# Causal masks of a transformer block on TensorE: one-head banks masked in VectorE's reduction, two-head banks by narrower matmuls

## Chip, cores and metric

One core of one Trainium2 chip. The metric is the device time of one execution in microseconds, the slowest core's; with one core it is that core's.

## What is computed

A transformer block on x of 4 batches x 1024 tokens x 256 values, in fp32: x + attention(xn) + ffn(xn), with xn the normalised x. Attention has 16 heads of 16 values, rotary positions and a causal mask; the feed-forward part has 16 blocks of 64 hidden units, of which each token uses the 4 that a router rates highest.

```python
q, k = rope(split_heads(x @ Wq.T + bq)), rope(split_heads(x @ Wk.T + bk))
att = jnp.einsum('bhqd,bhkd->bhqk', q, k) / scale
att = jax.nn.softmax(jnp.where(mask, att, -jnp.inf), axis=-1)
y = jnp.einsum('bhqk,bhkd->bhqd', att, v)          # then @ Wo.T + bo
...
mask = the TOPK = 4 of NBLK = 16 blocks with the highest router probability
h = jax.nn.relu(jnp.where(mask[:, :, None], xf @ w1b + b1b, 0.0))
y = jnp.einsum('nib,dib->nd', h, w2b) + b2
```

## The kernel before

**Groups and units.** The 4 batches x 16 heads are done in 16 groups of 4 heads (`GROUPS`, `GH`). Softmax needs the maximum of every row first, so each group's scores are computed twice. Once with queries on the partitions, for the maxima: twelve blocks `MAXU` = (tile of 128 queries, half of the keys, width), whose rows VectorE reduces (`max_unit`, L1571, reduction at L1580). The maxima are then turned (`turn_maxima`), sent through DRAM and placed as extra rows of the queries' stack. The second time with keys on the partitions, for the probabilities: twelve `UNITS` (half of the queries, tile of 128 keys), whose scores ScalarE takes through the exponential (L1118) into `probs`; `pv` (L1375) multiplies them with the values.

**Banks and parts.** TensorE's rows are used as two strips of 64, one head in each, so that matmuls come in pairs that run side by side. A unit up to 256 wide puts two heads side by side into each of its two banks and is done in one part; a wider one has one head in a bank and is done in two parts (`parts`, L62; `MAX_PARTS`). Seven banks are shared by all users.

**The mask.** A unit on the diagonal adds a table of -1e30 above the diagonal onto a square of 128 x 128. That is done by bf16 matmuls into the same bank: identity times triangle, in two steps of 64 rows of contraction, on both strips, so four matmuls a part (`max_unit`, L1295 to 1318, `score`, L1348 to 1373). `tri_halves` and `eye_halves` hold the triangle and the identity, cut into their two halves of 64 rows. In a bank with two heads each mask matmul covers both heads' squares, 256 columns. Of the twelve blocks of `MAXU` eight are on the diagonal, and of the twelve `UNITS` eight: four of each with one head in a bank (384 and 512 wide, two parts), four with two heads (128 and 256 wide, one part).

```python
square = tri_halves[rows, step, None, :].broadcast_to([STRIP, each, P])
last = nc.tensor.matmul(squares[s], eye_halves[rows, step, :], square, start=False, stop=(step == 1),
                        tile_position=(s * STRIP, 0))
```

**The order.** All engines follow one list, `ORDER`, which a planner (`arrange`, from L270 on) writes before the kernel is built. It walks a clock in columns of TensorE at full speed, with a cost for each matmul group (`COST`, and `do_max`, `do_score`), for the read that frees its bank (`READ`, and the numbers in `do_max` and `do_score`), for VectorE's chores (`CHORE`) and for GpSimd's (`POOL`). Between maxima, scores and `pv` it fills in dense work: the projections, values and feed-forward matmuls of this and the next batch, from the list of `group_work(b, g)` (L174), each behind the unit number that stands with it. `may_work` and `work_ready` (L395) say whether the next of them can go; `pull` (L522) takes `hid2`, `ffn2` or `proj2` entries from further down the list when the planner has nothing else. Dense work is done in twins of two entries over both strips (`twin_steps`, matmuls at L1233): `hid2` is the feed-forward's first layer (`w1`), `ffn2` its second, `out2` the output projection of the batch before. GpSimd has its own order from the same planner: rotations and splits for q and k, `xn` (normalised x, L1013) and `gate` (L1006), which multiplies the hidden units by the chosen blocks' gates.

**The choice.** For the batches after the first, VectorE finds the four blocks of each token (`route`, `found`), TensorE turns the table (`chosenT`, L1205), VectorE copies it (L1569), and SyncE sends it to DRAM and back, spread over the partitions (`gates`, L863). SyncE's queue is in order. In `group_work(b, 0)` the work behind a new batch starts with `chosenT`, then `hid2(b, 0, 0)`; `out2(b - 1, 4, 6)` needs the last group's `y`, which goes o_norm to y_scratch (L872) to rope_sb (L883).

## Time and profile before

| | |
|---|---|
| median of 3 runs | 801.75 us (798.91 to 803.65) |
| the profiled execution | 798.72 us, its span 796.9 us |
| TensorE matmuls (PE) busy | 758.0 us, 95% |
| weight loads (PEld) busy | 507.4 us, 64% |
| VectorE (DVE) busy | 564.1 us, 71% |
| ScalarE (ACT) busy | 410.6 us, 52% |
| GpSimd (POOL) busy | 256.6 us, 32% |
| granted TensorE clock, mean | 0.989 |

The span runs from the first to the last instruction of one profiled execution. Busy time of an engine is the union of its instructions; matmuls are pipelined, so PE's busy time says little about how full it is, and the start of one matmul to the start of the next says more. The chain is the work that ended last, followed back from the last instruction; its shares say which engine and line the time hangs on. "Idle before" is the time an engine stood before instructions of a group, with what ended it.

### The profile page before, as it was taken

The numbers are of one execution on the slowest core, as the hardware profiler recorded it, in microseconds if no ns is written. First come the engines' busy times: TensorE is split into PE (matmuls) and PEld (weight loads), VectorE is DVE, ScalarE is ACT, GpSimd is POOL, SyncE is SP. The second block draws the span as 40 slices with busy tenths as digits, with TensorE's granted clock in tenths as the row PEclk, the third lists the DMA queues.
The fourth block names the chain that finished last, engine by engine and source line by source line (L and its number), as shares of the span: only waits on it lengthen the run. The fifth ranks groups of instructions, "written<-read, shape, count | busy, mean of one in ns | idle before, by whom it ended". The sixth has DMA issues, their size and how long they took to land.

```text
span 796.9 us, 18882 instructions
## 1 busy us (share of the span) xinstructions
PE 758.0 (95%) x7467; PEld 507.4 (64%) x7467; DVE 564.1 (71%) x1235; ACT 410.6 (52%) x890; POOL 256.6 (32%) x159
## 2 busy tenths in 40 slices
PE   7989999999989699999999999999999999999998
PEld 3678865555646456666677665756676665677675
DVE  6758858787778568677687777868567677777322
ACT  4404455655563554545455545554656555555573
POOL 3290133664000166751506031935602022011110
PEclk9999999999999799999999999999999999999999
DMA  7982706452251746317071664434254363510012
GB/s 255 300 172 83 175 2 148 172 101 95 61 170 27 153 160 146 151 40 178 5 169 61 118 166 93 128 122 96 81 97 135 67 139 98 135 36 24 5 55 80
DMA packets 60038, 89.66 MB, mean 113 GB/s; under 512 B 13312, under 2 KB 40576, under 8 KB 59952
## 3 DMA queue, kind: packets, MB, share of 16 engines
q1 hardware_dynamic: 59952, 88.46, 42.4%
q8 instruction: 61, 1.00, 0.6%
q14 instruction: 25, 0.20, 0.1%
HBM read 49.81 MB, written 38.63 MB: 111 GB/s over the span
## 4 chain that ended last, share of the span: by engine, by line
PE 85%; DVE 6%; ACT 4%; DMA 2%; issue 2%; SPq 0%; ACTq 0%; DVEq 0%
PE banks L1233 37%; PE o_bank L1385 16%; PE banks L1362 10%; PE banks L1307 9%; PE banks L1371 4%; PE banks L1316 3%; ACT probs L1118 2%; PE banks L1187 2%; DVE row_max L1580 2%; DVE part_max L1580 1%; DMA y_scratch<-o_norm 1%; PE banks L1196 1%; PE banks L1213 1%; ACT hT L1104 1%; DVE max_pcT L1593 1%
## 5 line engine op out<-in xcount | busy, mean ns | idle before, releaser
L1118 ACT ACTIVATE probs<-banks 128x512 f32<-128x512 f32 (+2 forms) x640 | 316.6, 555 | 290.8 <-PE banks L1371 191.0
L1580 DVE TENSOR_REDUCE row_max<-banks 128x1 f32<-128x384 f32 (+3 forms) x384 | 210.4, 596 | 102.0 <-PE banks L1316 101.4
L1580 DVE TENSOR_REDUCE part_max<-banks 128x1 f32<-128x512 f32 x256 | 160.7, 682 | 39.2 <-PE banks L1307 38.1
L1307 PE MATMUL banks<-k_st,q_st 48*128 48x512 f32 (+3 forms) x768 | 175.1, 465 | 8.9 <-issue 2.5
L1362 PE MATMUL banks<-q_st,k_st 50*128 50x512 f32 (+3 forms) x768 | 160.1, 429 | 9.7 <-ACT probs L1118 4.5
L1006 POOL TENSOR_TENSOR hT<-hT,gates 128x512 f32<-128x512 f32 x48 | 55.4, 1159 | 332.8 <-ACT hT L1104 181.7
L1233 PE MATMUL banks<-w_sb,hT 64*128 64x256 f32 x1024 | 139.6, 387 | 0.0
L1385 PE MATMUL o_bank<-probs,v_sb 128*17 128x512 f32 (+3 forms) x1536 | 133.4, 487 | 2.2 <-DVE o_norm L1619 1.1
L1233 PE MATMUL banks<-xnT,w_sb 64*128 64x256 f32 x960 | 129.3, 389 | 3.5 <-ACT hT L1104 1.6
L1307 PEld LDWEIGHTS banks<-k_st,q_st 48*128 48x128 f32 x768 | 79.6, 187 | 54.2 <-issue 27.4
L1233 PEld LDWEIGHTS banks<-xnT,w_sb 64*128 64x128 f32 x960 | 90.7, 186 | 19.7 <-DVE part_max L1580 4.3
L1233 PEld LDWEIGHTS banks<-w_sb,hT 64*128 64x128 f32 x1024 | 99.5, 189 | 5.6 <-issue 0.5
L1362 PEld LDWEIGHTS banks<-q_st,k_st 50*128 50x128 f32 x768 | 76.6, 186 | 39.7 <-issue 13.3
L1385 PEld LDWEIGHTS o_bank<-probs,v_sb 128*17 128x17 f32 x1536 | 40.4, 97 | 86.7 <-issue 60.4
L1104 ACT ACTIVATE hT<-banks,b_sb 128x256 f32<-128x256 f32 x128 | 54.1, 473 | 59.9 <-PE banks L1233 33.2
L1316 PE MATMUL banks<-tri_halves,eye_halves 64*128 64x128 bf16 (+1 forms) x768 | 66.2, 241 | 0.0
L1371 PE MATMUL banks<-eye_halves,tri_halves 64*128 64x128 bf16 (+1 forms) x768 | 65.6, 241 | 0.0
L976 POOL TENSOR_TENSOR rope_sb<-rope_sb,sin_sb 128x1024 f32<-128x1024 f32 x14 | 33.1, 2364 | 92.8 <-DVE rope_sb L1523 92.8
L1612 DVE STREAM_TRANSPOSE o_bank<-o_bank 128x512 f32<-128x512 f32 x31 | 22.6, 729 | 43.6 <-PE o_bank L1385 43.5
L1316 PEld LDWEIGHTS banks<-tri_halves,eye_halves 64*128 64x128 bf16 x768 | 26.1, 96 | 23.6 <-issue 16.3
L1013 POOL TENSOR_SCALAR x_sb<-x_sb,mv,rstd 128x256 f32<-128x256 f32 x24 | 29.1, 1224 | 34.6 <-DVE rstd L1501 34.6
L1233 PE MATMUL banks<-wo_sb,rope_sb 64*128 64x256 f32 x224 | 32.3, 408 | 5.6 <-DMA rope_sb<-y_scratch 5.2
(104 smaller groups left out, 640.5 us busy)
## 6 DMA issues: line engine op xcount, KB each, us to landing
term_scratch<-highs SPq DMA_DIRECT2D x28, 512.0 KB, 3.6
q_st<-term_scratch SPq DMA_DIRECT2D x32, 384.0 KB, 6.3
k_st<-term_scratch SPq DMA_DIRECT2D x32, 384.0 KB, 9.7
y_scratch<-o_norm SPq DMA_DIRECT2D x31, 256.0 KB, 2.9
term_scratch<-rope_sb SPq DMA_DIRECT2D x14, 512.0 KB, 4.4
gates<-gate_scratch SPq DMA_DIRECT2D x24, 256.0 KB, 6.1
acc<-in_x SPq DMA_DIRECT2D x8, 512.0 KB, 3.9
rope_sb<-y_scratch SPq DMA_DIRECT2D x15, 256.0 KB
```

The costliest lines, as they stand in the source:

```text
L976: nc.gpsimd.tensor_tensor(y2, y2, sin_sb[:], ALU.mult).then_inc(rotated, 1)
L1006: nc.gpsimd.tensor_tensor(hT[:, blocks, :], hT[:, blocks, :], gates[:, q % 2, blocks, :], ALU.mult).then_inc(gated, 1)
L1013: nc.gpsimd.tensor_scalar(x_sb[:, t, :], x_sb[:, t, :], mv[:, t, 0:1], rstd[:, t:t + 1], ALU.subtract, ALU.mult).then_inc(xn_ready, 1)
L1104: nc.scalar.activation(hT[:, m, :], filled("hid", b, q, m)[:, 0:QTR], ACT.Relu, bias=b1_sb[:, m:m + 1]).then_inc(s_out, 1)
L1118: nc.scalar.activation(to, heads, ACT.Exp, scale=SCALE).then_inc(s_out, 1)
L1233: last = nc.tensor.matmul(tiles[i][:, 0:moving.shape[-1]], lhsT(rows, k, i), moving, start=not second and k == 0, stop=second and k == las ...
L1307: last = nc.tensor.matmul(pair[s][:, d * w:(d + 1) * w], q_st[rows, at, p * each + d, i * P:(i + 1) * P], k_st[rows, at, p * each + d, c * ...
L1316: last = nc.tensor.matmul(squares[s], eye_halves[rows, step, :], square, start=False, stop=(step == 1), tile_position=(s * STRIP, 0))
L1362: last = nc.tensor.matmul(pair[s][:, d * w:(d + 1) * w], k_st[rows, at, p * each + d, j * P:(j + 1) * P], q_st[rows, at, p * each + d, q0: ...
L1371: last = nc.tensor.matmul(squares[s], tri_halves[rows, step, :], eye, start=False, stop=(step == 1), tile_position=(s * STRIP, 0))
L1385: last = nc.tensor.matmul(o_bank[h * OW:h * OW + VW, q0:HALF], v_sb[:, b % 2, j, g * GH + h, :], probs[:, h, PROBS_AT[u]:PROBS_AT[u] + HAL ...
L1580: nc.vector.tensor_reduce(to, bank, AX.X, ALU.max).then_inc(m_out, 1)
```

## The change

In the maxima, units with one head in a bank get no mask matmuls any more: VectorE's reduction becomes `tensor_tensor_reduce`, which adds the table `tri` (bf16, zero but for its last 128 columns) to the bank, writes the sum back over it and gives the row maximum, from the start value `LOWEST`. Units with two heads in a bank, in the maxima and in the scores, keep four mask matmuls, but each step covers only those 64 columns of a head's square in which its half of the identity is not zero: 128 columns instead of 256. For that the identity has to be the moving operand in the maxima too, and the stationary one is the triangle turned (`tri_back`). One-head units of the scores are masked as before. Two tables more are loaded. The planner's costs follow, and `hid2` of a later batch may no longer be placed before the planner has placed that batch's `chosenT`; in `group_work(b, 0)` `out2(b - 1, 0, 2)` stands behind `hid2(b, 0, 2, 4)` now.

```diff
--- before
+++ after
@@ -73,7 +73,7 @@
 AHEAD = NU * GH + 8
-SWITCH, SWAP = 480, 600
+SWITCH, SWAP, MASK = 480, 600, 430
 V_LEAD, S_LEAD = 2000, 2000
@@ -177,8 +177,8 @@
         if b:
-            w += after(0, [("chosenT", b)] + hid2(b, 0, 0)) + after(4, out2(b - 1, 0, 2))
-            w += after(5, hid2(b, 0, 2, 4)) + after(7, out2(b - 1, 4, 6) + hid2(b, 0, 6))
+            w += after(0, [("chosenT", b)] + hid2(b, 0, 0)) + after(5, hid2(b, 0, 2, 4))
+            w += after(5, out2(b - 1, 0, 2)) + after(7, out2(b - 1, 4, 6) + hid2(b, 0, 6))
         else:
@@ -345,9 +345,9 @@
         heads += each
-        masks = 0 if i > 3 and c == 0 else 2 * P
-        for at in fill_pair(what, (w + masks) * each // PAIR):
-            read(what, at, each // PAIR * 5 * w // 2 + 190)
+        plain = i > 3 and c == 0
+        for at in fill_pair(what, w * each // PAIR + (MASK if each == GH else 0)):
+            read(what, at, each // PAIR * 5 * w // 2 + (190 if plain or each == GH else 310))
         if k in (3, NU - 1) and what[3] == MAX_PARTS[k] - 1:
@@ -360,7 +360,7 @@
         scored += each
-        columns = each // PAIR * (width(k) + (2 * P if diagonal(*UNITS[k]) else 0))
+        columns = each // PAIR * width(k) + (MASK if diagonal(*UNITS[k]) else 0)
         for at in fill_pair(what, columns):
@@ -396,6 +396,8 @@
             return swapped[what[:-1]] <= clock
+        if kind == "hid2" and b and b not in gates:
+            return False
         if kind == "ffn2" and b:
@@ -599,7 +601,7 @@
 def block_kernel(nc, x, wqT, bq, wkT, bk, wvT, bv, woT, bo, rwT, rb, w1T, b1, w2T, b2,
-                 cos_c, sin_c, ident_c, identb_c, tri_halves_c, eye_halves_c, sel_c, wo_last_c, term_scratch, max_scratch, y_scratch, gate_scratch, out):
+                 cos_c, sin_c, ident_c, identb_c, tri_c, tri_halves_c, tri_back_c, eye_halves_c, sel_c, wo_last_c, term_scratch, max_scratch, y_scratch, gate_scratch, out):
     with ExitStack() as ctx:
@@ -628,7 +630,9 @@
         identb = sb("identb", [P, P], BF16)
+        tri = sb("tri", [P, HALF], BF16)
         tri_halves = sb("tri_halves", [P, 2, P], BF16)
+        tri_back = sb("tri_back", [P, 2, P], BF16)
         eye_halves = sb("eye_halves", [P, 2, P], BF16)
@@ -744,6 +748,8 @@
             sp.dma_start(tri_halves[:], tri_halves_c).then_inc(mask_in, 16)
+            sp.dma_start(tri[:], tri_c).then_inc(mask_in, 16)
+            sp.dma_start(tri_back[:], tri_back_c).then_inc(mask_in, 16)
             sp.dma_start(eye_halves[:], eye_halves_c).then_inc(mask_in, 16)
@@ -1292,13 +1298,26 @@
+            def mask_squares(squares, table):
+
+                each = squares[0].shape[1]
+                for step in range(2):
+                    columns = slice(0, P) if each == 1 else slice(step * STRIP, (step + 1) * STRIP)
+                    for s in range(PAIR):
+                        rows = slice(s * STRIP, (s + 1) * STRIP)
+                        eye = eye_halves[rows, step, None, columns]
+                        last = nc.tensor.matmul(squares[s][:, :, columns], table[rows, step, :],
+                                                eye.broadcast_to([STRIP, each, columns.stop - columns.start]), start=False,
+                                                stop=(step == 1), tile_position=(s * STRIP, 0))
+                return last
+
             def max_unit(n, k, p):
                 i, c, w = MAXU[k]
-                mask = i // 4 == c
+                mask = i // 4 == c and MAX_PARTS[k] == 1
                 each = GH // MAX_PARTS[k] // PAIR
@@ -1308,13 +1327,7 @@
                 if mask:
-                    squares = [bank[:, 0:each * w].rearrange("p (d w) -> p d w", w=w)[:, :, w - P:] for bank in pair]
-                    for step in range(2):
-                        for s in range(PAIR):
-                            rows = slice(s * STRIP, (s + 1) * STRIP)
-                            square = tri_halves[rows, step, None, :].broadcast_to([STRIP, each, P])
-                            last = nc.tensor.matmul(squares[s], eye_halves[rows, step, :], square, start=False, stop=(step == 1),
-                                                    tile_position=(s * STRIP, 0))
+                    last = mask_squares([bank[:, 0:each * w].rearrange("p (d w) -> p d w", w=w)[:, :, w - P:] for bank in pair], tri_back)
                 last.then_inc(m_fill, PAIR)
@@ -1363,13 +1376,7 @@
                 if mask:
-                    squares = [bank[:, 0:each * w].rearrange("p (d w) -> p d w", w=w)[:, :, 0:P] for bank in pair]
-                    for step in range(2):
-                        for s in range(PAIR):
-                            rows = slice(s * STRIP, (s + 1) * STRIP)
-                            eye = eye_halves[rows, step, None, :].broadcast_to([STRIP, each, P])
-                            last = nc.tensor.matmul(squares[s], tri_halves[rows, step, :], eye, start=False,
-                                                    stop=(step == 1), tile_position=(s * STRIP, 0))
+                    last = mask_squares([bank[:, 0:each * w].rearrange("p (d w) -> p d w", w=w)[:, :, 0:P] for bank in pair], tri_halves)
                 last.then_inc(s_fill, PAIR)
@@ -1422,7 +1429,7 @@
                 if what == ("chosenT", 0):
-                    pe.wait_ge(mask_in, 64)
+                    pe.wait_ge(mask_in, 96)
                 if what == ("hid", 0, 0, 0):
@@ -1576,6 +1583,11 @@
                     heads = slice(p * each + s, (p + 1) * each, PAIR)
+                    if half == c and MAX_PARTS[k] == 2:
+                        h = p * each + s
+                        nc.vector.tensor_tensor_reduce(bank[:, 0], bank[:, 0], tri[:, HALF - w:HALF], 1.0, LOWEST, ALU.add, ALU.max,
+                                                       row_max[:, n % 2, half, h, at:at + 1]).then_inc(m_out, 1)
+                        continue
                     to = part_max[:, heads, at] if half and c == 0 else row_max[:, n % 2, half, heads, at]
@@ -1692,7 +1704,7 @@
             turn_halves(0, 3)
-            dve.wait_ge(mask_in, 64)
+            dve.wait_ge(mask_in, 96)
             for what in STEPS:
@@ -1737,7 +1749,7 @@
     return {"cos": cos, "sin": sin, "ident": eye, "identb": eye.astype(bf), 
-            "tri_halves": strips(tri[:, HALF - P:]).astype(bf), "eye_halves": strips(eye).astype(bf),
+            "tri": tri.astype(bf), "tri_halves": strips(tri[:, HALF - P:]).astype(bf), "tri_back": strips(tri[:, HALF - P:].T).astype(bf), "eye_halves": strips(eye).astype(bf),
             "sel": sel.astype(bf)}
```

## Rows read from the trace of the kernel before

**Rows 1.** The page: busy times, and the chain's shares by engine

```profile
PE 758.0 (95%) x7467; PEld 507.4 (64%) x7467; DVE 564.1 (71%) x1235; ACT 410.6 (52%) x890; POOL 256.6 (32%) x159
...
PE 85%; DVE 6%; ACT 4%; DMA 2%; issue 2%; SPq 0%; ACTq 0%; DVEq 0%
```

**Rows 2.** The chain of waits, whole span: shares by line

```profile
by line: PE banks L1233 37.0%; PE o_bank L1385 16.0%; PE banks L1362 10.1%; PE banks L1307 9.3%; PE banks L1371 3.5%; PE banks L1316 3.5%; ACT probs L1118 2.2%; issue 1.9%; PE banks L1187 1.8%; DVE row_max L1580 1.6%; DVE part_max L1580 1.4
```

**Rows 3.** Window 46:751: length; PE, PEld, DVE, ACT, POOL busy; clock; DMA

```profile
46.00:751.00 705.00, 675.88 (x6880) 454.10 (x6880) 522.55 (x1108) 365.46 (x790) 234.20 (x142) 0.99 0.41 105
```

**Rows 4.** Timeline of PE: start, duration, line, tiles, shapes, count

```profile
301.62 0.64 PE L1307 MATMUL banks<-k_st,q_st 48*128 48x512 f32 x2
...
302.17 0.36 PE L1362 MATMUL banks<-q_st,k_st 50*128 50x256 f32 x1
...
309.09 0.29 PE L1316 MATMUL banks<-tri_halves,eye_halves 64*128 64x128 bf16 x4
309.21 1.08 PE L1233 MATMUL banks<-w_sb,hT 64*128 64x256 f32 x8
...
311.90 0.42 PE L1316 MATMUL banks<-tri_halves,eye_halves 64*128 64x256 bf16 x4
312.13 1.05 PE L1233 MATMUL banks<-w_sb,hT 64*128 64x256 f32 x8
312.81 0.61 PE L1307 MATMUL banks<-k_st,q_st 48*128 48x512 f32 x2
313.24 0.42 PE L1362 MATMUL banks<-q_st,k_st 50*128 50x512 f32 x2
```

**Rows 5.** Lines, shapes apart: busy us, mean ns | idle before

```profile
L1307 PEld LDWEIGHTS banks<-k_st,q_st 48*128 48x128 f32 x768 | 79.6, 187 | 54.2 <-issue 27.4 <-DVE part_max L1580 7.4 <-ACT probs L1118 6.8
...
L1316 PE MATMUL banks<-tri_halves,eye_halves 64*128 64x128 bf16 x512 | 39.7, 224 | 0.0
...
L1316 PE MATMUL banks<-tri_halves,eye_halves 64*128 64x256 bf16 x256 | 26.5, 275 | 0.0
...
L1316 PEld LDWEIGHTS banks<-tri_halves,eye_halves 64*128 64x128 bf16 x768 | 26.1, 96 | 23.6 <-issue 16.3
```

**Rows 6.** VectorE's lines: two of the page, three with shapes kept apart

```profile
L1580 DVE TENSOR_REDUCE row_max<-banks 128x1 f32<-128x384 f32 (+3 forms) x384 | 210.4, 596 | 102.0 <-PE banks L1316 101.4
L1580 DVE TENSOR_REDUCE part_max<-banks 128x1 f32<-128x512 f32 x256 | 160.7, 682 | 39.2 <-PE banks L1307 38.1
...
L1580 DVE TENSOR_REDUCE row_max<-banks 128x2 f32<-128x256 f32 x64 | 24.2, 421 | 17.6 <-PE banks L1316 17.5
...
L1615 DVE TENSOR_TENSOR o_bank<-o_bank,recip 128x256 f32<-128x256 f32 x31 | 13.4, 432 | 1.1
...
L1555 DVE MATCH_VALUE_LOAD marked<-top,logits 128x8 f32 x32 | 2.8, 87 | 0.1
```

**Rows 7.** Waits of PE: total us, times, longest

```profile
PE banks L1233 <- DMA rope_sb<-y_scratch: 5.2, 1, 5.2
```

**Rows 8.** Timeline 180:280, and stretch 262:275 by engines (columns as rows 3)

```profile
200.51 1.13 PE L1233 MATMUL banks<-xnT,w_sb 64*128 64x256 f32 x8
...
251.42 0.61 PE L1205 MATMUL banks<-identb,chosen 128*16 128x128 bf16 x8
...
258.35 0.41 SPq L872 DMA_DIRECT2D y_scratch<-o_norm  x1
...
272.53 2.08 PE L1233 MATMUL banks<-wo_sb,rope_sb 64*128 64x256 f32 x8 [5.22 <-DMA rope_sb<-y_scratch]
...
275.28 2.28 POOL L1006 TENSOR_TENSOR hT<-hT,gates 128x512 f32<-128x512 f32 x2 [87.59 <-DMA gates<-gate_scratch]
...
262.00:275.00 13.00, 6.78 (x32) 3.65 (x30) 7.39 (x15) 6.04 (x12) 0.00 (x0) 0.65 0.70 148
```

**Rows 9.** Timeline 24:50 and DMA totals of 0:50

```profile
45.79 0.50 PE L1307 MATMUL banks<-k_st,q_st 48*128 48x512 f32 x2 [2.54 <-issue]
...
DMA packets 9334, 13.08 MB, mean 262 GB/s; under 512 B 1728, under 2 KB 7488, under 8 KB 9332
```

## The prediction

> **What bounds the kernel now.** I read the page first. TensorE's matmuls (PE) are busy for 95% of the span, and the chain of work that ended last lies on PE for 85% of its length, on VectorE (DVE) for 6% and on ScalarE (ACT) for 4% [rows 1]. A busy PE alone would say little; that the chain stays on it says that an instruction taken from PE's stream shortens the kernel, as long as nothing else becomes late. The chain by line then tells what the masks are worth: the mask matmuls of the maxima (L1316) and of the scores (L1371) hold 3.5% each, 7.0% of 796.9 us = 55.8 us [rows 2]. Third, the stretches: from 46 to 751 us, where all attention work lies, PE is busy for 675.9 of 705 us and DVE for 522.6, a load of 0.74 [rows 3]. Last, the timeline, for what one block of mask matmuls costs in PE's order.
>
> **One-head banks of the maxima lose their masks.** Eight of the twelve blocks in `MAXU` lie on the diagonal; four of them (384 or 512 wide) are done in two parts with one head in each bank. A part has 2 steps x 2 strips = 4 mask matmuls, so 4 x 2 x 16 groups = 128 blocks, 512 matmuls, as the list of lines says [rows 5]. A block costs what it delays the next matmul: 309.09 to 309.21, 0.12 us [rows 4]. (The 224 ns of one matmul overlap and would overstate it.) 128 x 0.12 = **-15.4 us**. A second reading: a 512-wide unit with its mask runs from 301.62 to the next matmul at 302.17, 0.55; one without from 312.81 to 313.24, 0.43; again 0.12 [rows 4]. Bounds 0.06 (half of it was covering the next fp32 weight load) and 0.15 (a quarter more: the ends of these readings are good to some 0.03): -7.7 to -19.2.
>
> **Two-head banks get narrow masks.** In a two-head bank a mask matmul now has 256 columns. The change gives each step only the 64 columns a head in which its half of the identity is not zero, so 128. For the maxima this also swaps the operands (the triangle becomes stationary, hence the turned table). There are 64 such blocks in the maxima (256 matmuls [rows 5]) and, by the same widths of `UNITS`, 64 in the scores. A wide block takes 311.90 to 312.13, 0.23 us; a block with 128 columns is the 0.12 above [rows 4]. 2 x 64 x 0.11 = **-14.1 us** (bounds -7.7 at 0.06 a block, -14.7 at 0.115). One-head masks of the scores stay as they are: nothing.
> Check against the chain: by these lengths all masks of today cost 2 x (128 x 0.12 + 64 x 0.23) = 60.2 us, the chain gives them 55.8 [rows 2], a factor 0.93. So the two terms together are 0.93 x 29.5 = **-27.4 us**.
>
> **What follows a narrow mask.** Eight fp32 matmuls take 1.08 us behind a narrow block (309.21) and 1.05 behind a wide one (312.13) [rows 4]: their first weight load had less cover. 128 blocks x 0.03 = **+3.8 us** (0 to 7).
>
> **VectorE.** 256 reductions, 128 of 512 and 128 of 384 columns, become one instruction that adds a bf16 table, writes the sum back over the bank and gives the maximum. Nothing in this trace is that instruction. Nearest: a reduction of 256 columns takes 421 ns and a tensor-tensor of 256 with its result in the bank 432 [rows 6], so the stream itself should cost +11. The maximum is a second result; the nearest short extra instruction takes 87 ns [rows 6]. Bounds +10 and +100 ns (the doubled stream is a rival below); I take +50, in the middle, which is also what the diff's planner charges (310 for 190, 120 columns at 2.4 GHz): 12.8 us more of DVE. The reductions hold 1.6% + 1.4% of the chain, 23.9 us, for 210.4 + 160.7 = 371.1 us busy [rows 2, 6], 6.4%: **+0.8 us** (0.2 to 1.6).
> The Trainium skill ("VectorE: DVE Perf Modes", "Two Vector instructions with no wait between them") says that an op which also writes out its accumulator is two instructions, the second an accumulator read; no row here shows it. If the read costs what the match load does, 87 + 11 ns, the term would be +1.6.
>
> **DVE's thinner cover.** DVE's load goes from 0.74 to (522.6 + 12.8) / (705 - 24) = 0.79, its slack from 0.26 to 0.21. If what the chain spends on these reductions grows as the slack shrinks, 23.9 us become 29: **+5 us** (0 to 15). What is late next is thus a bank of the maxima. ACT is busy for 365.5 of 705 us [rows 3]: its cover stays.
>
> **First-layer blocks behind the turned choice.** Today the planner may pull `hid2` of a new batch ahead of `chosenT`: from 195.16 to 205.81 us PE runs two such blocks of batch 1, four groups of eight matmuls of 1.1 us, of which one stands here, while its choice is turned only at 251.42 [rows 8]. Their gate is then queued on GpSimd, which stands 87.6 us until 275.28 with batch 2's x_sb behind it [rows 8]; nobody waits for that, so freeing POOL is worth nothing here. But those 4.4 us of PE work are missing later: behind the choice PE runs dry at 267.3 and waits 5.22 us for y_scratch's way to rope_sb (stored 258.35, used 272.53), and its granted clock in 262:275 is 0.65 [rows 8]. The change moves both blocks behind the choice, in front of that wait: **-4.4 us** (-8 with the clock that is then kept, +4 if PE runs dry in the other place). On the SP queue nothing moves: the same transfers in the same order. `out2` of the older batch goes from behind the fifth to behind the sixth unit, after two blocks of ready work: 0; if that cover fails, it is again this 5 us.
>
> **The start.** Two more tables, 128 + 64 KB, go ahead of the weights on a DMA system that moves 262 GB/s and is full, and PE waits 2.54 us for the first stack at 45.79 [rows 9]: 192 KB at that rate, **+0.7 us** (to 1.7 with two issues of 0.5 us).
>
> **Sum.** The profiled execution took 798.7 us (span 796.9 and 1.8 around it): 798.7 - 27.4 + 3.8 + 0.8 + 5.0 - 4.4 + 0.7 = 777.2. The median of the runs shown is 3.0 above this execution, so **780 us**, -2.7%. All kind ends together give 762, all unkind ones about 810.
>
> **Rivals.**
> *A, slower: the fused instruction streams at half rate.* Between 256 and 512 columns a reduction grows by 682 - 421 = 261 ns [rows 6], so half rate adds 0.52 us at 512 and 0.39 at 384: 128 x 0.91 = 117 us of DVE, a load of 0.94. If DVE alone set the pace, the stretch would need 640 us, less than PE's, and the kernel 780; by the rule of slack above (0.26 to 0.06) the 23.9 us grow by 80, 860. In between: 820. It decides from about +0.25 us an instruction, where the added waits eat the gain. For it: two inputs, a written stream and a running maximum at once. Against: the tensor-tensor at 432 already has two inputs and a written bank at full rate. The Trainium skill ("DVE: opcode table, instruction layouts, handler registers and perf-mode slots", "6. Datapath and trigger behaviour") has programs that send a result back to an earlier stage lose cycles, the built-in scan half its rate, while a stage that reads its own last result does not; no row here tells which this is. Chance 0.12.
> *B, same: the planner's new order opens other waits.* Every length in the planner changes, so the order is another everywhere. Two more stalls like that of 262:275, 5.2 us idle and some 2 at half clock, and the old one kept: 780 + 4.4 + 14 = 798. For it: the other two choices meet the same loads of y. Against: in the whole execution PE waits for a y load once [rows 7]. Chance 0.12.
> *C, faster by less: weight loads take the masks' place.* Then each removed or narrowed block gives 0.06: -15.4 instead of -27.4, 792. For it: an fp32 weight load takes 187 ns against a mask's 96 [rows 5]. Against: the 0.12 between a unit with and without a mask. The Trainium skill ("TensorE: Matmul & The Clock Gate", "LDWEIGHTS (loading the stationary operand)") makes a load of 128 columns 107 ns; with each step that long the narrow form would give only 0.23 - 0.21, 2.6 us in all. By that rule the trace disagrees: two steps with their loads take 0.12 together. Chance 0.14.
>
> **Chances and range.** Forecast 0.62, C 0.14, B 0.12, A 0.12. A measurement here tells 0.5%, 4 us. Faster: forecast, C and a few of B, 0.78; same 0.10; slower, A, 0.12. The range takes in C, B and the forecast's own bounds and leaves out A and the joint ends: 766 to 800.
>
> **What would show it.** L1316's one-head form gone and its rest at 128 columns; L1371's two-head form too; PE's chain shorter by about 27 us at those lines; the new DVE instruction at 0.69 to 0.79 us for 512 columns (1.2 would be A); DVE busy about 577 us; the maxima's DVE line near 29 us of the chain (far more is A or an order that fits worse); GpSimd's long wait for gates gone; PE's wait for rope_sb near 1 us and no dip of the clock at batch 1 (dips elsewhere are B); the first maxima near 46.5 us. The prediction is wrong if the masks' time comes back as idle PE, or if PE's remaining matmuls stand further apart than now.

## The result, and the profile after

The change made the kernel slower by 0.6%: 807.3 us median of 19 runs (801.2 to 818.4) against 802.1 for the kernel before, measured beside it; ratio 1.0064, 95% interval 1.0044 to 1.0084. The forecast was 780 us, range 766 to 800. Two of the 19 runs (814.9 and 818.4 us), and one each of e5 and e14 below, fell in a slower state and are left out of all ratios and of the table (without them the median of after is 806.5).

The page of after, span and shares, answers to [rows 1]:

```profile
span 801.9 us, 18116 instructions
...
PE 754.8 (94%) x6955; PEld 503.5 (63%) x6955; DVE 572.9 (71%) x1491; ACT 412.1 (51%) x890; POOL 256.7 (32%) x159
...
PE 79%; DVE 7%; ACT 6%; DMA 4%; issue 3%; SPq 1%; ACTq 0%; DVEq 0%
```

The 512 mask matmuls are gone, but PE is busy for only 3.2 us less, and of the chain's 85% PE has kept 79; the rest went to ACT, DMA, DVE and issue. The chain by line (as [rows 2]), then window 46:751 (as [rows 3]):

```profile
by line: PE banks L1239 35.2%; PE o_bank L1392 16.1%; PE banks L1375 10.4%; PE banks L1326 8.5%; ACT probs L1124 4.6%; PE banks L1309 3.4%; issue 2.6%; DMA y_scratch<-o_norm 2.2%; PE banks L1193 1.8%; DVE banks L1588 1.5%; DVE row_max L1592
```

```profile
46.00:751.00 705.00, 667.63 (x6309) 446.55 (x6310) 528.66 (x1356) 364.24 (x784) 234.19 (x142) 0.96 0.40 105
```

All masks (L1309) hold 3.4% of 801.9 = 27.3 us, where L1316 and L1371 held 55.8: the saving of 28.5 us is there. Against it ACT's `probs` went from 2.2% to 4.6% of the chain, and the granted clock of this window from 0.99 to 0.96. The lines by shape (as [rows 5] and [rows 6]):

```profile
L1588 DVE CUSTOM_DVE_ANT_0 banks<-banks,tri 128x512 f32<-128x512 f32 x128 | 85.2, 718 | 21.1 <-PE banks L1326 20.8
L1588 DVE CUSTOM_DVE_ANT_0 banks<-banks,tri 128x384 f32<-128x384 f32 x128 | 68.8, 585 | 27.0 <-PE banks L1326 26.4
...
L1588 DVE DVE_READ_ACCUMULATOR2_ANT row_max<- 128x1 f32 x256 | 36.2, 141 | 0.0
L1592 DVE TENSOR_REDUCE row_max<-banks 128x2 f32<-128x256 f32 x64 | 24.0, 417 | 13.7 <-PE banks L1309 13.6
```

```profile
L1309 PE MATMUL banks<-eye_halves,tri_halves 64*128 64x128 bf16 x768 | 59.4, 224 | 0.0
...
L1309 PE MATMUL banks<-eye_halves,tri_back 64*128 64x128 bf16 x256 | 20.2, 225 | 0.0
```

The fused operation is two instructions, of 718 (or 585) ns and a read of 141 ns; no 256-column mask is left. PE's waits (as [rows 7]):

```profile
PE banks L1375 <- ACT probs L1124: 6.8, 17, 0.8
PE banks L1239 <- DMA rope_sb<-y_scratch: 6.7, 2, 3.6
PE banks L1326 <- DVE row_max L1588: 5.0, 6, 1.7
PE banks L1375 <- DVE part_max L1592: 3.9, 3, 2.1
```

PE waits for y's way to `rope_sb` twice, not once. Last, PE's timeline around the turned choice of batch 1 (as [rows 8]) and the stretches of 25 us there:

```profile
222.28 0.79 PE L1326 MATMUL banks<-k_st,q_st 48*128 48x512 f32 x2 [0.26 <-ACT probs L1124]
223.34 0.80 PE L1375 MATMUL banks<-q_st,k_st 50*128 50x512 f32 x2 [0.28 <-ACT probs L1124]
224.98 0.80 PE L1375 MATMUL banks<-q_st,k_st 50*128 50x512 f32 x2 [0.84 <-ACT probs L1124]
225.70 6.41 PE L1392 MATMUL o_bank<-probs,v_sb 128*17 128x512 f32 x32
...
238.72 1.02 PE L1211 MATMUL banks<-identb,chosen 128*16 128x128 bf16 x8
...
243.83 1.08 PE L1239 MATMUL banks<-xnT,w_sb 64*128 64x256 f32 x8
...
278.06 1.14 PE L1239 MATMUL banks<-wo_sb,rope_sb 64*128 64x256 f32 x8 [3.60 <-DMA rope_sb<-y_scratch]
```

```profile
205.00:230.00 25.00, 20.70 (x154) 10.46 (x156) 22.50 (x89) 13.49 (x32) 4.58 (x4) 0.75 0.67 179
230.00:255.00 25.00, 23.09 (x242) 13.72 (x236) 14.10 (x32) 13.52 (x30) 5.18 (x5) 0.90 0.02 6
255.00:280.00 25.00, 17.94 (x114) 13.10 (x113) 17.23 (x46) 7.34 (x14) 0.00 (x0) 0.78 0.57 111
...
216.00:218.00 2.00, 1.51 (x12) 1.11 (x12) 1.81 (x14) 1.75 (x4) 0.00 (x0) 0.93 1.05 193
218.00:220.00 2.00, 2.00 (x12) 1.39 (x8) 1.71 (x6) 1.55 (x7) 0.00 (x0) 0.50 1.05 188
```

With `hid2` held back, PE has from 219 us to the turned choice at 238.72 only scores, maxima and `pv` to do, pair by pair as ACT empties the banks. The clock has fallen just ahead of that: the last two rows show 0.93 and then 0.50, the lower of its two levels. Before the fall PE had six short waits for ACT and DVE between 206 and 218 us, of 0.16 to 0.73 us; but the kernel before has such waits as well (0.33, 0.67 and 0.62 us between 209 and 215 us) and keeps 1.00, so this doesn't show what lowers the clock. At the lower level two score matmuls take 0.80 us instead of 0.50. The 32 of `o_bank` take 6.41 us; they took 2.35 at 212.10, so more than the clock slows them. The wait that the blocks were to fill is still 3.60 us long.

**What the clock takes.** Span times the mean granted clock is what the kernel would take at full clock if all of it went with the clock; the rest is a bound on what the clock took. Before: 796.9 x 0.989 = 788.1, rest 8.8. After: 801.9 x 0.966 = 774.6, rest 27.3. At full clock the change would be 13.5 us ahead; 18.5 us go to the clock. The clock has three digits and a span is one execution: differences of this product are good to some 4 us. It is called the **clocked span** below. Over all runs of a kernel the means of the product are 778.1 for after and 788 for before (as measured beside the experiments), with median clocks of 0.966 and 0.985: 10 us ahead at full clock, some 14 us to the clock.

### The profile page after: what moved, and what is told of

The parts are those of the page before. It is cut to its first block, busy times and chain, and to the rows that moved or that the text cites. A ratio compares the mean times of both kernels' runs of the same rounds, so it can differ in the third digit from the quotient of the medians.

```text
span 801.9 us, 18116 instructions
## 1 busy us (share of the span) xinstructions
PE 754.8 (94%) x6955; PEld 503.5 (63%) x6955; DVE 572.9 (71%) x1491; ACT 412.1 (51%) x890; POOL 256.7 (32%) x159
## 4 chain that ended last, share of the span: by engine, by line
PE 79%; DVE 7%; ACT 6%; DMA 4%; issue 3%; SPq 1%; ACTq 0%; DVEq 0%
PE banks L1239 35%; PE o_bank L1392 16%; PE banks L1375 10%; PE banks L1326 8%; ACT probs L1124 5%; PE banks L1309 3%; DMA y_scratch<-o_norm 2%; PE banks L1193 2%; DVE banks L1588 1%; DVE row_max L1592 1%; DMA rope_sb<-y_scratch 1%; DVE part_max L1592 1%; PE banks L1202 1%; PE banks L1219 1%; DVE max_pcT L1605 1%
## 5 line engine op out<-in xcount | busy, mean ns | idle before, releaser
L1326 PE MATMUL banks<-k_st,q_st 48*128 48x512 f32 (+3 forms) x768 | 178.9, 475 | 11.0 <-DVE row_max L1588 5.0
L1588 DVE CUSTOM_DVE_ANT_0 banks<-banks,tri 128x512 f32<-128x512 f32 (+1 forms) x256 | 153.3, 651 | 48.2 <-PE banks L1326 47.2
L1392 PE MATMUL o_bank<-probs,v_sb 128*17 128x512 f32 (+3 forms) x1536 | 138.8, 503 | 0.0
L1239 PE MATMUL banks<-xnT,w_sb 64*128 64x256 f32 x960 | 132.8, 392 | 3.6 <-issue 1.0
L1375 PEld LDWEIGHTS banks<-q_st,k_st 50*128 50x128 f32 x768 | 79.2, 191 | 58.8 <-ACT probs L1124 21.0
L1239 PEld LDWEIGHTS banks<-w_sb,hT 64*128 64x128 f32 x1024 | 102.0, 190 | 6.8 <-issue 1.3
L1239 PEld LDWEIGHTS banks<-xnT,w_sb 64*128 64x128 f32 x960 | 92.6, 188 | 17.8 <-DVE part_max L1592 4.8
L1592 DVE TENSOR_REDUCE row_max<-banks 128x2 f32<-128x256 f32 (+1 forms) x128 | 64.9, 551 | 24.1 <-PE banks L1309 23.2
L1309 PE MATMUL banks<-eye_halves,tri_halves 64*128 64x128 bf16 x768 | 59.4, 224 | 0.0
L1239 PE MATMUL banks<-wo_sb,rope_sb 64*128 64x256 f32 x224 | 36.4, 449 | 7.0 <-DMA rope_sb<-y_scratch 6.7
L1309 PEld LDWEIGHTS banks<-eye_halves,tri_halves 64*128 64x128 bf16 x768 | 26.1, 96 | 20.2 <-issue 13.6
```

Source lines behind the costliest of these rows:

```text
L1239: last = nc.tensor.matmul(tiles[i][:, 0:moving.shape[-1]], lhsT(rows, k, i), moving, start=not second and k == 0, stop=second and k == las ...
L1309: last = nc.tensor.matmul(squares[s][:, :, columns], table[rows, step, :], eye.broadcast_to([STRIP, each, columns.stop - columns.start]), ...
L1326: last = nc.tensor.matmul(pair[s][:, d * w:(d + 1) * w], q_st[rows, at, p * each + d, i * P:(i + 1) * P], k_st[rows, at, p * each + d, c * ...
L1375: last = nc.tensor.matmul(pair[s][:, d * w:(d + 1) * w], k_st[rows, at, p * each + d, j * P:(j + 1) * P], q_st[rows, at, p * each + d, q0: ...
L1392: last = nc.tensor.matmul(o_bank[h * OW:h * OW + VW, q0:HALF], v_sb[:, b % 2, j, g * GH + h, :], probs[:, h, PROBS_AT[u]:PROBS_AT[u] + HAL ...
L1588: nc.vector.tensor_tensor_reduce(bank[:, 0], bank[:, 0], tri[:, HALF - w:HALF], 1.0, LOWEST, ALU.add, ALU.max, row_max[:, n % 2, half, h, ...
```

## The experiments

Three theories. **T1**: the new instructions gain, the new order of the work loses it (1a by the rule that holds `hid2` back, 1b by the planner's costs). **T2**: the mask matmuls kept the granted clock up; without them it falls in any order. **T3**: the fused instruction is too slow. Ratios are to the kernel before, run beside each; half an interval is about 0.003, 2.5 us. 1% is 8 us. The clock and the clocked span in the table are those of the one profiled execution; where an argument rests on the clock, the median over the runs is given beside it.

| run | instructions | order | us | ratio (95%) | clock | clocked span |
|---|---|---|---|---|---|---|
| before | old | before | 801 | 1 | 0.989 | 788.1 |
| after | new | after | 806.5 | 1.0064 (1.0044 to 1.0084) | 0.966 | 774.6 |
| e1 | new | before | 791.6 | 0.9888 (0.9854 to 0.9923) | 0.974 | 770.3 |
| e2 | old | after | 814.4 | 1.0166 (1.0141 to 1.0191) | 0.975 | 793.1 |
| e3 | new, plain reduction | after | 807.0 | 1.0077 (1.0050 to 1.0103) | 0.964 | 778.6 |
| e4 | new | after, `out2` back | 800.2 | 1.0005 (0.9974 to 1.0035) | 0.968 | 771.4 |
| e5 | new | before + rule | 794.9 | 0.9896 (0.9829 to 0.9964) | 0.972 | 774.7 |
| e6 | new | as e4, no rule, gates behind choice | 800.1 | 0.9972 (0.9941 to 1.0003) | 0.972 | 773.6 |
| e7 | narrow masks alone | before | 797.7 | 0.9934 (0.9908 to 0.9961) | 0.985 | 785.6 |
| e8 | narrow + fused, no mask left out | before | 799.2 | 0.9956 (0.9927 to 0.9984) | 0.983 | 783.8 |
| e9 | one-head part alone | before | 794.7 | 0.9914 (0.9889 to 0.9940) | 0.985 | 782.4 |
| e10 | new | before + both maxima's costs | 805.1 | 1.0042 (1.0016 to 1.0069) | 0.966 | 776.0 |
| e11 | new | before + scores' cost | 796.2 | 0.9932 (0.9909 to 0.9954) | 0.983 | 775.1 |
| e12 | new | before, gates behind choice | 790.9 | 0.9875 (0.9853 to 0.9898) | 0.976 | 770.1 |
| e13 | new | before + maxima's cost on PE | 794.3 | 0.9926 (0.9899 to 0.9954) | 0.981 | 777.3 |
| e14 | new | before + maxima's cost on DVE | 801.5 | 1.0007 (0.9980 to 1.0034) | 0.968 | 775.6 |
| e15 | new | after, maxima's costs back | 802.8 | 1.0022 (1.0007 to 1.0036) | 0.970 | 777.0 |
| e16 | new | before, control 320 | 807.1 | 1.0080 (1.0052 to 1.0108) | 0.968 | 782.0 |
| e17 | new | before, control 192 | 789.5 | 0.9850 (0.9813 to 0.9888) | 0.985 | 776.2 |
| e18 | old | control 320 | 816.3 | 1.0163 (1.0135 to 1.0190) | 0.983 | 797.3 |

### Instructions or order: e1 to e3

e1 is after with the whole planner of before (all hunks of the diff between lines 76 and 400 taken back), e2 is before with the planner of after. In e3 one-head banks are reduced plainly:

```diff
-                    if half == c and MAX_PARTS[k] == 2:
-                        h = p * each + s
-                        nc.vector.tensor_tensor_reduce(bank[:, 0], bank[:, 0], tri[:, HALF - w:HALF], 1.0, LOWEST, ALU.add, ALU.max,
-                                                       row_max[:, n % 2, half, h, at:at + 1]).then_inc(m_out, 1)
-                        continue
```

e3 leaves the masks of the one-head maxima out of the computation altogether.

e1: 

> The changed kernel's instructions (fused maximum, narrow masks, two more tables), issued in the order that the planner of before writes. Theory 1 (the new order leaves TensorE without dense work ahead of the turned choice, since hid2 of the next batch may no longer go there): the masks' saving shows, 775 to 785 us, the clock as before the change, about 0.99. Theory 2 (the mask matmuls were what kept the granted clock up while TensorE waited for banks; without them it falls in any order): about 800 us and a clock near 0.97. Theory 3 (the fused instruction holds banks longer and costs what the masks gave): about 800 us with the clock at 0.99 and more waits for VectorE.

e2: 

> The kernel of before with all its mask matmuls and plain reductions, issued in the order that the changed planner writes. Theory 1: slower than before by what the order costs, 820 to 830 us, with the clock down at 0.96 to 0.97. Theory 2: the masks are there, so the clock stays at 0.99 and the time at about 802. Theory 3: about 802.

e3: 

> The changed kernel with a plain reduction in the one-head banks of the maxima: their squares above the diagonal are left unmasked, the maxima may come out larger. It takes 33 ns off each of 256 instructions (718 against 685 ns at 512 columns) and the accumulator reads of 141 ns. Theories 1 and 2: within 4 us of the changed kernel, 803 to 808. Theory 3: 780 to 790.

The new instructions gain 1.1% in the old order and the new order costs 1.8% on top (1.0064 - 0.9888, 14 us); the old instructions lose 1.7% by it (13 us). So the order costs the same with either set, and the part of T1 that speaks of the order holds. The rest of it missed: T1 expected 775 to 785 us and a clock of 0.99 for e1 and 820 to 830 for e2, T2 about 800 and 802. Both came out in between, which neither theory alone explains. e3 is no faster than after, T3 falls. Its line by shapes prices the fused instruction, 550 for 384 columns against 585 and 683 against 718, +35 ns:

```profile
L1587 DVE TENSOR_REDUCE row_max<-banks 128x1 f32<-128x512 f32 x128 | 80.9, 683 | 23.8 <-PE banks L1326 23.3
L1587 DVE TENSOR_REDUCE row_max<-banks 128x1 f32<-128x384 f32 x128 | 64.6, 550 | 29.7 <-PE banks L1326 29.0
```

The stretches of e1 there, to be held against those of after:

```profile
205.00:230.00 25.00, 21.28 (x180) 12.13 (x180) 20.29 (x68) 15.81 (x38) 0.00 (x0) 0.86 0.63 162
230.00:255.00 25.00, 23.17 (x230) 12.80 (x224) 19.13 (x68) 12.38 (x32) 0.00 (x0) 0.86 0.08 23
255.00:280.00 25.00, 19.79 (x150) 12.85 (x152) 16.26 (x41) 9.92 (x20) 3.38 (x3) 0.86 0.71 142
```

Where after loses against e1 can be located, since both have the same 6,955 matmuls: counting the columns that these have moved since the start (a sum over each trace), after is 3.9 us ahead of e1 at e1's 185 us, 5.3 behind at 269, 2.1 behind at 461, 11.2 behind at 534 and 11.0 at the end. So there are two places, 9 us each: around the turned choice of batch 1, and the same part of batch 2. In the second the moved projection stands (after, PE's timeline):

```profile
463.19 1.14 PE L1239 MATMUL banks<-wo_sb,rope_sb 64*128 64x256 f32 x8
463.97 0.58 PE L1375 MATMUL banks<-q_st,k_st 50*128 50x512 f32 x2
467.68 2.08 PE L1239 MATMUL banks<-wo_sb,rope_sb 64*128 64x256 f32 x8 [3.13 <-DMA rope_sb<-y_scratch]
```

Its y was asked for at 463.18 on the SP queue and PE stands for it 3.13 us; behind that the same eight matmuls take 2.08 us instead of 1.14, at the lower clock level, and the row below, 455 to 475, has a clock of 0.83. e1 has nothing like it there:

```profile
455.00:475.00 20.00, 16.38 (x122) 12.63 (x120) 12.16 (x29) 8.29 (x16) 3.76 (x4) 0.83 0.78 150
```

```profile
455.00:475.00 20.00, 19.53 (x164) 12.40 (x160) 14.70 (x31) 9.57 (x20) 6.91 (x5) 1.00 0.65 159
```

(The first row is after's, the second e1's.)

### The rule and the moved projection: e4, e5, e6, e12

e4 is after with `out2` back behind the fifth unit; e5 is e1 with the rule alone; e6 is e4 without the rule, a gate of a batch whose choice is not turned yet being queued on GpSimd only behind that choice; e12 is e1 with gates queued like that. The hunk of e4 and e6, then that of e6 and e12:

```diff
-            w += after(0, [("chosenT", b)] + hid2(b, 0, 0)) + after(5, hid2(b, 0, 2, 4))
-            w += after(5, out2(b - 1, 0, 2)) + after(7, out2(b - 1, 4, 6) + hid2(b, 0, 6))
+            w += after(0, [("chosenT", b)] + hid2(b, 0, 0)) + after(4, out2(b - 1, 0, 2))
+            w += after(5, hid2(b, 0, 2, 4)) + after(7, out2(b - 1, 4, 6) + hid2(b, 0, 6))
```

```diff
-        if kind == "hid2" and b:
-            pool_work(max(ready["scalar"], gates.get(b, 0)), ("gate", b, what[2], what[3] // 2))
+        if kind == "hid2" and b and b not in gates:
+            waiting.append(("gate", b, what[2], what[3] // 2))
+        elif kind == "hid2" and b:
+            pool_work(max(ready["scalar"], gates[b]), ("gate", b, what[2], what[3] // 2))
...
             gates[what[1]] = ready["vector"] + GATES
+            pool_work(gates[what[1]], *waiting)
+            waiting.clear()
```

e4: 

> The changed kernel with out2(b - 1, 0, 2) again behind the fifth unit, ahead of hid2(b, 0, 2, 4); the rule that hid2 waits for the choice stays. Theory 1: the rule is what costs, so 803 to 811 us; out2 is the only dense work that may then go earlier, which gives at most its own two blocks. Theories 2 and 3: no difference, 807.

e5: 

> The changed kernel's instructions in the order of the planner of before (old costs, out2 in its old place), with the one rule added that hid2 of a new batch waits for its turned choice. Theory 1a (the rule is what makes the new order slow): 800 to 808 us, against 791.6 for the same instructions without the rule. Theory 1b (the new costs make the order slow, not the rule): 788 to 795.

e6: 

> The changed kernel with the new costs, out2 in its old place, and hid2 free to go ahead of the choice again; only its gate on GpSimd is queued behind the choice, so that GpSimd does not stand at it. Theory 1a: TensorE has its dense work back ahead of the choice: 780 to 790 us, clock 0.975 or more. Theory 1b: no better than with the rule, 798 to 803. Theory 2 (the clock falls for want of mask matmuls in any order): not under 790, clock 0.97.

e12: 

> The new instructions, the costs of before and the projection in its old place, the first-layer blocks free to go ahead of the turned choice, and their gates queued on GpSimd behind it, so that no gate stands waiting in front of the blends. If GpSimd's wait for the turned choice holds up nothing that TensorE waits for, this is 790 to 793, as the order of before; if it does, it is 785 to 789. Slower than 795 would say that the gates, queued later, come too late for the second layer.

Moving `out2` costs 0.6% (after against e4). Yet e4 still waits for y at both places, at the first one for longer than after; what the move changed is not one wait but the whole order around it. PE's timeline of e4:

```profile
279.24 2.08 PE L1239 MATMUL banks<-wo_sb,rope_sb 64*128 64x256 f32 x8 [7.43 <-DMA rope_sb<-y_scratch]
466.96 1.93 PE L1239 MATMUL banks<-wo_sb,rope_sb 64*128 64x256 f32 x8 [3.65 <-DMA rope_sb<-y_scratch]
```

The rule is worth nothing that can be told: e5 against e1 +0.1% (half intervals of 0.35 and 0.7%), e4 against e6 +0.3%. Nor does it shorten the wait that it was to fill. In e5, where nothing else of the planner is new, PE waits for y longer than the 4.2 us of e1:

```profile
276.87 2.08 PE L1239 MATMUL banks<-wo_sb,rope_sb 64*128 64x256 f32 x8 [8.75 <-DMA rope_sb<-y_scratch]
```

The gates queued behind the choice neither help nor hurt (e12 against e1 -0.1%): GpSimd's long wait costs nothing that can be told. e6 would have been 780 to 790 us by 1a and is 800.1. 1a is not the main cause.

### The planner's costs: e10, e11, e13 to e18

e10 and e11 are e1 with the new costs of the maxima or of the scores alone, e13 and e14 split e10's edit, and e15 takes it back from after. e16 to e18 are controls, prices that mean nothing (no one-head maximum has a mask now). The hunks of e13, of e14, and of e16 and e18 (in e17 it is `3 * P // 2`):

```diff
-        masks = 0 if i > 3 and c == 0 else 2 * P
-        for at in fill_pair(what, (w + masks) * each // PAIR):
+        for at in fill_pair(what, w * each // PAIR + (MASK if each == GH else 0)):
```

```diff
-            read(what, at, each // PAIR * 5 * w // 2 + 190)
+            read(what, at, each // PAIR * 5 * w // 2 + (190 if plain or each == GH else 310))
```

```diff
-        masks = 0 if i > 3 and c == 0 else 2 * P
+        masks = 0 if i > 3 and c == 0 else 5 * P // 2
```

e10: 

> The new instructions in an order in which the planner has the new cost of the maxima alone (no rule, the projection in its old place). The new costs together cost about 3 to 8 us over 791.6. If the maxima's cost (170 columns less of TensorE for each one-head pair, 120 ns more of VectorE) makes the bad order, this is 795 to 800; if the scores' cost does, it is within 2 us of 791.6.

e11: 

> The mirror of the run before: the new instructions in an order in which the planner has the new cost of the scores' masks alone (430 for a pair instead of 256 or 512). If the scores' cost makes the bad order this is 795 to 800, if the maxima's does it is within 2 us of 791.6. If both stay within 2 us of 791.6, the costs do harm only together with the rule.

e13: 

> The new instructions in the order of the old planner, in which only TensorE's price for the maxima is new (a one-head pair costs its own columns, without 256 for masks). If the harm is in TensorE's price, this is 800 to 806; if it is in VectorE's it is within 3 us of 791.6.

e14: 

> The mirror: only VectorE's price for the maxima is new (310 instead of 190 for each bank that the fused instruction reads, where the trace gives 33 ns more). If the harm is in VectorE's price, this is 800 to 806; if in TensorE's, within 3 us of 791.6. If both halves are near 792 the harm takes both, and if both are near 800 any new price does it.

e15: 

> The kernel after with the maxima's two prices taken back to those of before; the scores' price, the rule and the moved projection stay new. If the maxima's prices bring the 13.5 us also here, it is 793 to 797; if rule and move do their harm with any prices (about 5 and 7 us), it is 800 to 804.

e16: 

> A control: the new instructions in the order of the old planner with a price that means nothing, 320 columns of masks for a pair of maxima instead of 256. The order of the instructions changes on every engine by as much as in the other runs. If the costs do harm by what they say, this is within 3 us of 791.6. If any shift of the hand-tuned order does harm, it is 797 to 805.

e17: 

> A second control: the new instructions, the old planner, 192 columns of masks for a pair of maxima instead of 256, a step towards the true price, which is 0 for a one-head pair. If almost any redrawn order loses what the tuned one had, this is 795 to 803. If the prices do harm or good by how true they are, it is below 791.6.

e18: 

> The old instructions, masks and all, in the first control's order (320 columns instead of 256). If the order of before is a favourable one for any instructions, this is 811 to 817, as the other redrawn order with these instructions (814.4). If the control order is bad only for the new instructions, for instance because their VectorE or TensorE work comes to other lengths, it is 800 to 806.

Against e1 the maxima's costs add 1.5% (their half on DVE alone 1.2%, on PE 0.4%), the scores' cost 0.4%. (A difference of 0.4% lies at the edge of the intervals.) The 1.5% looked like a culprit, 310 for a read that takes 35 ns more, until the other two runs: after with the maxima's costs taken back is still 1.3% above e1, so the rest of the new planner does nearly as much harm without them and the shares do not add up; and the meaningless 320 adds 1.9%, more than any true part. With the old instructions it adds 1.6% (e18), as the planner of after did (e2). The other control, 192, is the fastest of all, 0.4% below e1, which the intervals don't tell apart, where 795 to 803 us had been expected if almost any new order loses; but the price that is true for a one-head pair, 0 (e13), is 0.4% above e1, so truth of the price is not what orders these runs. T1b therefore holds in another form than it was put: **no one edit is at fault; most orders tried are worse than the one of before.** Under the new instructions thirteen orders ran; e1's is matched only by e5, e12 and e17, e11 and e13 are 0.4% above it, and the other seven 0.8 to 1.9%.

T2 has to be asked in one and the same order. Three orders ran with both sets of instructions (clock: median over the runs; clocked span: mean over the runs):

| order | runs | clock, old and new | clocked span, old and new | time, new against old |
|---|---|---|---|---|
| before | before, e1 | 0.985, 0.976 | 787.7, 772.0 | -1.1% |
| after | e2, after | 0.978, 0.966 | 794.5, 778.1 | -1.0% |
| control 320 | e18, e16 | 0.980, 0.972 | 797.7, 782.5 | -0.8% |

(The last column is good to some 0.4%.) In each order the new instructions take 15 to 16 us off the clocked span, near the 17.1 of the forecast, but only 7 to 9 us off the time, and the clock is 0.008 to 0.012 lower. So the clock falls with the new instructions in every order in which that was measured, and the order of after takes another 0.007 to 0.010: instructions and order have about half each of the fall from 0.985 to 0.966. This is T2 as far as it was tested. It does not say that the mask matmuls themselves held the clock up; what stands in their place may as well be what lowers it. The level isn't fixed by the instructions: e17 has no one-head mask in the maxima either and keeps 0.984 (median), e13 0.981, e11 only 0.974 (its profiled execution, with 0.983, was its fastest). The old instructions did not run in e17's order. From 205 to 280 us e17 has the higher level for two stretches and PE's wait for y 3.22 us, where e16 waits 7.66:

```profile
205.00:230.00 25.00, 21.31 (x208) 12.23 (x204) 21.02 (x66) 15.52 (x36) 0.00 (x0) 1.00 0.59 153
230.00:255.00 25.00, 21.45 (x236) 12.87 (x230) 19.90 (x72) 12.40 (x32) 0.00 (x0) 1.00 0.11 34
255.00:280.00 25.00, 20.20 (x160) 13.13 (x158) 14.52 (x37) 9.98 (x20) 6.55 (x6) 0.86 0.76 162
```

```profile
280.30 2.08 PE L1237 MATMUL banks<-wo_sb,rope_sb 64*128 64x256 f32 x8 [7.66 <-DMA rope_sb<-y_scratch]
```

Yet e17's busy share in these rows (21.31 and 21.45 of 25) is no higher than in e1's at 0.86, so the busy share of such a stretch doesn't tell its clock. Nor is either mask saving by itself enough: in the order of before the median clock is 0.985 with the one (e7), 0.983 with the other (e9) and 0.976 with both (e1).

### The parts in the order of before: e7, e8, e9

e7 keeps the one-head masks and the plain reduction; e8 keeps the masks but uses the fused instruction, so that the triangle is added twice; e9 has the one-head part alone, with two-head masks over all columns. The hunk of e7 and e8, then that of e9:

```diff
-                mask = i // 4 == c and MAX_PARTS[k] == 1
+                mask = i // 4 == c
```

```diff
-                    columns = slice(0, P) if each == 1 else slice(step * STRIP, (step + 1) * STRIP)
+                    columns = slice(0, P)
```

e7: 

> The order of before; two-head banks get the narrow masks, one-head banks of the maxima keep their mask matmuls and the plain reduction. Path terms as forecast (128 blocks x 0.11 us, of which some is lost to the next weight load): 788 to 792 us if the clock stays at 0.989. Theory 2: the clock falls to 0.98 and 794 to 799 are left.

e8: 

> The order of before; narrow masks as in the change, one-head banks of the maxima are masked twice, by their matmuls and by the fused instruction, so against the kernel with narrow masks alone only VectorE's instruction differs. Theory 3: 10 us or more slower than that kernel. Otherwise 0 to 3 us slower (33 ns x 256 = 8.4 us of VectorE, a tenth of it on the path), the clock as in that kernel.

e9: 

> The order of the kernel before; the one-head maxima lose their masks and take the fused instruction with its table, the squares of the two-head banks keep wide mask matmuls. If the parts add up, it is the full set of instructions in that order (791.6) plus the 4.1 us that the narrow masks alone gave, so 795 to 796, with a granted clock between 0.975 and 0.98. If the maxima's masks mattered only through the granted clock it is nearer 799.

Narrow masks alone give 0.7% (5.3 us); 788 to 792 us had been expected at an unchanged clock, and the clock did stay (median 0.985, as before), so the two-head part itself is worth less than forecast. The fused instruction costs 0.2% (1.8 us), which is inside the intervals; taking away the 128 blocks then gives 0.7% (e1 against e8, 5.4 us). The clocked span of that last step falls by 13.5 us (13.0 by the means of all runs), close to the 14.3 of the forecast. The chains of e8 and of e1 show where the rest of it went:

```profile
by line: PE banks L1237 37.1%; PE o_bank L1390 16.2%; PE banks L1373 10.3%; PE banks L1324 9.1%; PE banks L1307 5.4%; issue 2.1%; ACT probs L1122 2.1%; PE banks L1191 1.8%; DVE part_max L1590 1.4%; DMA y_scratch<-o_norm 1.3%; DVE max_pcT L1
by line: PE banks L1237 36.1%; PE o_bank L1390 17.0%; PE banks L1373 10.5%; PE banks L1324 9.1%; PE banks L1307 3.6%; ACT probs L1122 3.0%; issue 2.4%; PE banks L1191 2.0%; DVE banks L1586 1.8%; DVE part_max L1590 1.4%; DMA y_scratch<-o_nor
```

The masks (L1307) fall by 14.6 us and the dense matmuls' share (L1237) by 10.3, with the same dense work. Against that `probs` rises by 7.0 us (2.1% to 3.0%), `o_bank` by 5.3 with the same work, and the fused reduction stands at 1.8%, where in e8 it is below 1.3%. So without these masks the chain goes over ACT and DVE in places where it had gone over PE, and time on them comes in for part of the time saved.

The one-head part alone (e9) gives 0.9% (6.9 us). Added to e7's 5.3 us that would be 12.2 for both, and e1 gives 9.0; the intervals are too wide to call this a loss.

## Why the prediction was wrong

- **The masks' 27.4 us.** As an amount of chain this was right: 28.5. As time it was not: in the order of before all new instructions together give 9.0 us (e1), where the forecast's terms without the order's, -27.4 + 3.8 + 0.8 + 5.0 + 0.7, make -17.1. The clocked span of e1 lies 17.8 below that of before. By the means of all runs it is 15.7 below, so most of the missing 8 us is the clock, 0.976 for 0.985 (medians), and it is missing in all three orders that ran with both sets. The step that failed is not written as one: the sum took every microsecond of mask chain as time, with the clock of before and with the waits for ACT as they were; the only place at which it thought of the clock is the -8 of the first-layer blocks.
- **Two-head masks, -13.1 of it, and the +3.8 behind them.** Together -9.3, measured 5.3 (e7) at an unchanged clock, so this term was too large by nearly half; 2 us when the masks are narrowed last (e1 against e9), inside the intervals. The +3.8 was not tried by itself.
- **The fused instruction.** +50 ns taken, +35 found; DVE busy 572.9 for 576.9. By the Trainium skill ("VectorE: DVE Perf Modes", "Two Vector instructions with no wait between them") an accumulated result is a second instruction: the trace agrees, the read is there 256 times at 141 ns. The time per fused instruction and the +8.8 us of DVE's busy time show that it mostly runs beside the next one. Rival A is refuted.
- **DVE's cover, +5 with +0.8.** e8 against e7 gives +1.8 for the instruction, inside the intervals. Of the chain these reductions hold 33 us in e1 and 32 in after, for 24 before and the forecast's 29 (summed over the whole chain of each trace). PE's waits for the maxima's reduction, all lines summed over the view of the waits, come to 12.7 us in after and 11.8 in e1 against 8.1 before, so the sign was right.
- **`hid2` behind the turned choice, -4.4: failed.** The blocks did move behind the choice at 238.72, but did not fill the wait, which is there with 3.60 us. The values matmuls (`wv_sb`) moved up in their stead, and from 219 us to the choice PE had no dense work left: the short waits for `probs` and 0.75 of clock from 205 to 230. The forecast priced the place that they go to, and the one that they leave only as "+4 if PE runs dry". Tried alone (e5), the rule gives nothing that can be told, and the wait is 8.75 us.
- **`out2` behind the sixth unit, 0: failed.** 0.6%, about 5 us, by e4. It named the price if the cover failed (5 us) and gave it no weight.
- **ACT: "its cover stays": failed.** Its busy time did stay (364.2 for 365.5), its share of the chain doubled; in e1, in the order of before, it went from 2.2% to 3.0%. A load says how much work there is, not whether PE has something else to do while it is done.
- **Rival B was the right kind, 0.12, and too small.** It said two more stalls, +18.4 us on the forecast, "same". The order costs 14 us against e1; the 8 us that e1 itself misses are not B's, they are there in the order of before. It failed where it counted stalls behind y alone; the 3 us at 467 is one of them, but around the choice of batch 1 short waits for `probs` and a lower clock did as much. Its "against" (PE waits for y once in the execution) was a fact about one order, taken as one about the kernel.
- **GpSimd's freeing worth nothing**: right (e12), though its long wait is shorter and not gone (45.8 us in after for 87.6). **Start +0.7**: not seen, the first maxima start at 45.51, where it was 45.79 [rows 9]. **Rival C**: the 13 us of clocked span that the 128 one-head blocks give are 0.10 a block, which speaks against its 0.06; the 5.3 us of the 128 narrowed ones are 0.04 a block, so for these C is not refuted and nearer than the forecast's 0.11.

**What stays open.** Which relation in the order of before keeps PE fed and the clock up isn't found: no single edit, rule or move explains it, and the busy share of a stretch doesn't predict its clock. Why the clock is lower with the new instructions in three orders, though it stays with either half of them in the order of before, isn't found either. Whether the clock falls because of the short waits, or both have a common cause, was not tried by itself; that would need filling work in PE's gaps with the order unchanged. The clocked span assumes that all work goes with the clock, which it doesn't where PE waits.

e17 beats both kernels, 0.985 of before and 2.1% below after. It came from a control, so it is a lucky draw among orders; e12 (0.9875) and e1 (0.9888) can't be told from it.

## What to carry to other kernels

When a kernel's order comes out of a planner, test an edit of its costs apart from the edit of the instructions, and put beside it one or two prices that mean nothing: here these controls moved the time by -0.4% and +1.9%, the second more than the saving itself, and without them the maxima's costs would have stood as the cause. Run the old and the new instructions in each order, too: only that shows which share of a fallen clock belongs to which. Before crediting the removal of work on a busy engine, look at what it does while it waits for its suppliers, at the place that moved work leaves as much as at the one that it goes to. And give a new order of a tuned kernel a chance and a price of its own: under the new instructions only three of twelve others matched the order of before.

## What the runs showed that was not expected

- The mean granted clock of the profiled executions ranged from 0.966 to 0.985 over the kernels with the new instructions, at PE busy shares that differ little (window 46:751: 667.6 us at 0.96 in after, 671.3 at 0.97 in e1). PE does less work per busy microsecond there: 3.2 us less busy time in after for 28.5 us less of masks in the chain.
- A fused add and maximum of 512 columns in place takes 718 ns, a plain maximum 683: writing the bank back and reading a bf16 table cost 35 ns.
